# The node-side one-hot of a ball layer's edge stage: compared on VectorE from loaded ids, in place of a TensorE transpose and a ScalarE copy

## The diff under test

ScalarE no longer copies `hotT`, and TensorE no longer transposes `hot`. SyncE loads the destination ids of a pair from memory, as a row broadcast to all 128 partitions, into one of four buffers. VectorE compares them with the node number of each partition in the pair's window, and the result is `hotT`. `spread_hot` runs one pair ahead of the dot products; VectorE follows a second running window number for it. The two waits that bound `hot` to the transposes are replaced: TensorE's sum waits for `hot` itself, and ScalarE's `distances` has a wait of its own.

```diff
--- before.py
+++ after.py
@@ -123,6 +123,7 @@
     k.win_row = sb("win_row", [1, WPAIRS], I32)
     k.w2l, k.w2 = (sb(n, [P, DC, D], FP32) for n in ("w2l", "w2"))
     k.ones_r = sb("ones_r", [P, P], FP32R)
+    k.node_id = sb("node_id", [P, W], FP32)
     k.w13 = sb("w13", [P, DC, 2 * D], FP32)
     k.we3 = sb("we3", [P, 2 * D], FP32)
     k.br, k.bn, k.be, k.bias2, k.b2, k.gamma, k.beta = (
@@ -210,6 +211,7 @@
             @block.gpsimd
             def _(pool):
                 nc.gpsimd.iota(k.iota[:, :], [[1, P]], base=0, channel_multiplier=0, allow_small_or_imprecise_dtypes=True).then_inc(iotas, 1)
+                nc.gpsimd.iota(k.node_id[:, :], [[P, W]], base=0, channel_multiplier=1, allow_small_or_imprecise_dtypes=True).then_inc(iotas, 1)
                 nc.gpsimd.iota(part[:, :], [[1, 1]], base=0, channel_multiplier=1, allow_small_or_imprecise_dtypes=True).then_inc(iotas, 1)
                 nc.gpsimd.iota(tile_id[:, :], [[1, QT]], base=0, channel_multiplier=QT, allow_small_or_imprecise_dtypes=True).then_inc(iotas, 1)
                 nc.gpsimd.iota(step_row[:, :], [[1, SP_ // G], [0, G]], base=0, channel_multiplier=0, allow_small_or_imprecise_dtypes=True
@@ -231,7 +233,7 @@
                 nc.vector.memset(k.xs[:, W - 1, :], 0.0).then_inc(xs_zero, 1)
                 nc.vector.memset(k.ones[:, :], 1.0)
                 link(nc.vector.memset(k.agg[:, :, :], 0.0))
-                dve.wait_ge(iotas, 5)
+                dve.wait_ge(iotas, 6)
                 nc.vector.tensor_scalar(k.ident[:, :], k.iota[:, :], part[:, 0:1], None, ALU.is_equal)
 
                 dve.wait_ge(dst_loaded, 16)
@@ -941,6 +943,7 @@
         x_high = tmp("l2_x_high", [P, W, AW + 1], FP32R)
         x_low = tmp("l2_x_low", [P, W, AW + 1], FP32R)
         hotT = tmp("l2_hotT", [P, 4, G, P], FP32R)
+        ends = tmp("l2_ends", [P, HB, G, P], I32)
         scaled = tmp("l2_scaled", [P, 2, G, AW])
         junk = tmp("l2_junk", [P, 2, G, D])
         apart = tmp("l2_apart", [P, 2, G, P])
@@ -963,13 +966,13 @@
                 for w in range(W):
                     dve.wait_ge(x_split, w + 2)
                     nc.vector.tensor_tensor(x_low[:, w, 0:AW], k.xs[:, w, :], x_high[:, w, 0:AW].bitcast(FP32), ALU.subtract)
-        turn = [ctx.enter_context(nc.psum_tensor(f"l2_turn{j}", [P, G, D], FP32)) for j in range(2)]
         base = [ctx.enter_context(nc.psum_tensor(f"l2_base{j}", [P, G, 512], FP32)) for j in range(2)]
         seg = [ctx.enter_context(nc.psum_tensor(f"l2_seg{j}", [P, 512], FP32)) for j in range(2)]
         gathered = [sem(f"l2_gathered{j}") for j in range(RB)]
...
+        ends_in = [sem(f"l2_ends_in{j}") for j in range(HB)]
...
-             "idx_set", "issued", "hot_ready", "turned", "hotT_in", "expanded", "product_in", "apart_in", "dst2_in", "scaled_in", "summed", "added",
+             "idx_set", "issued", "hot_ready", "hotT_in", "expanded", "product_in", "apart_in", "dst2_in", "scaled_in", "summed", "added",
...
 
         def ticks(eng):
@@ -978,6 +981,18 @@
                 yield u, i, j, i * NH + j // HB, j % HB
 
         with nc.Block() as block:
+            @block.sync
+            def _(sp):
+                def load(u, p):
+                    wait(sp, hotT_in, u + 1 - HB)
+                    t = sp.value_load(k.tile_row[0:1, bass.DynSlice(u * G, 1)], min_val=0, max_val=T - G)
+                    sp.dma_start(ends[:, p, :, :], k.dst.rearrange("(o t e) -> o t e", o=1, e=P)[:, bass.DynSlice(t, G), :].broadcast_to([P, G, P])
+                                 ).then_inc(ends_in[p], 16)
+
+                for u, i, j, h, p in ticks(sp):
+                    load(u, p)
+                load(BALL_PAIRS, 0)
+
             @block.gpsimd
             def _(pool):
                 for u, i, j, h, _ in ticks(pool):
@@ -995,6 +1010,7 @@
                     set_indices(nc, k, idx, u, j, idx_set)
 
                 def distances(u, j):
+                    wait(act, hot_ready, u - 1)
                     for e in range(G):
                         last = nc.scalar.activation(apart[:, j % 2, e, :], k.iota[:, :], ACT.Abs, bias=col(k.rel_t, u * G + e), scale=-1.0)
                     last.then_inc(apart_in, 1)
@@ -1004,11 +1020,6 @@
 
                     act.wait_ge(apart_in, u + 1)
                     nc.scalar.activation(hot[:, j, :, :], apart[:, j % 2, :, :], ACT.Relu, bias=1.0, scale=-1.0).then_inc(hot_ready, 1)
-
-                def copy_hot(u, j):
-                    act.wait_ge(turned, u + 1)
-                    wait(act, expanded, u - 3)
-                    nc.scalar.activation(hotT[:, j % 4, :, :], turn[j % 2][:, :, 0:P], ACT.Copy).then_inc(hotT_in, 1)
 
                 def scale_rows(u, h, j):
                     act.wait_ge(factors_in, h + 1)
@@ -1034,18 +1045,14 @@
                 distances(0, 0)
                 distances(1, 1)
                 one_hot(0, 0)
-                copy_hot(0, 0)
                 distances(2, 2)
                 one_hot(1, 1)
-                copy_hot(1, 1)
                 distances(3, 3)
                 one_hot(2, 2)
                 for u, i, j, h, p in ticks(act):
                     if reached(u, LAG):
                         scale_rows(u - LAG, h + (p - LAG) // HB, (j - LAG) % RB)
                     one_hot(u + 3, (j + 3) % RB)
-                    copy_hot(u + 2, (j + 2) % RB)
-
                     distances(u + 4, (j + 4) % RB)
                     indices(u + AHEAD, (j + AHEAD) % RB)
                     if p == 2 and reached(u, HB):
@@ -1063,7 +1070,14 @@
             def _(dve):
                 before, after = Linked(dve, before_done, 15), Linked(dve, after_done, 6)
                 there = Windows(k, dve, LAG + 1)
+                ahead = Windows(k, dve, -1)
                 V = nc.vector
+
+                def spread_hot(u, h, j, w):
+
+                    dve.wait_ge(ends_in[j % HB], h * 16 + 16)
+                    wait(dve, expanded, u - 3)
+                    V.tensor_scalar(hotT[:, j % 4, :, :], ends[:, j % HB, :, :], col(k.node_id, w), None, ALU.is_equal).then_inc(hotT_in, 1)
 
                 def inner(u, i, j, e):
                     if e == 0:
@@ -1144,6 +1158,7 @@
                         link(V.scalar_tensor_tensor(f(fdst), f(gap), 1.0, f(g), ALU.add, ALU.mult))
                         V.tensor_tensor(f(fsrc), f(g), f(kb), ALU.mult).then_inc(factors_in, 1)
 
+                spread_hot(0, 0, 0, 0)
                 for u, i, j, h, p in ticks(dve):
                     def between(n):
 
@@ -1151,6 +1166,7 @@
                         if reached(u, back * HB):
                             small(part, n, h - back, (j // HB - back) % NH)
                     between(0)
+                    spread_hot(u + 1, h + (p + 1) // HB, (j + 1) % RB, ahead(u, j))
                     inner(u, i, j, 0)
                     between(1)
                     inner(u, i, j, 1)
@@ -1173,13 +1189,6 @@
                 mm = nc.tensor.matmul
                 here = Windows(k, pe, 0)
 
-                def turn_hot(u, j):
-                    pe.wait_ge(hot_ready, u + 1)
-                    wait(pe, hotT_in, u - 1)
-                    for e in range(G):
-                        last = nc.tensor.transpose(turn[j % 2][:, e, 0:P], hot[:, j, e, :], k.ident[:, :])
-                    last.then_inc(turned, 1)
-
                 def expand(u, j, w):
 
                     pe.wait_ge(hotT_in, u + 1)
@@ -1190,16 +1199,14 @@
                     last.then_inc(expanded, 1)
 
                 def segment(u, j):
+                    pe.wait_ge(hot_ready, u + 1)
                     pe.wait_ge(scaled_in, u * G + G)
                     wait(pe, added, u - 1)
                     for e in range(G):
                         last = mm(seg[j % 2][:, 0:AW], hot[:, j, e, :], scaled[:, j % 2, e, :], start=(e == 0), stop=(e == G - 1))
                     last.then_inc(summed, 1)
 
-                turn_hot(0, 0)
-                turn_hot(1, 1)
                 for u, i, j, h, p in ticks(pe):
-                    turn_hot(u + 2, (j + 2) % RB)
                     expand(u, j, here(u, j))
                     if reached(u, LAG):
                         segment(u - LAG, (j - LAG) % RB)
```

More of the change, by code:

```diff
@@ L969, in edges_ball @@
         gathered = [sem(f"l2_gathered{j}") for j in range(RB)]
-        (idx_set, issued, hot_ready, turned, hotT_in, expanded, product_in, apart_in, dst2_in, scaled_in, summed, added, squared, logq_in, root_in,
+        ends_in = [sem(f"l2_ends_in{j}") for j in range(HB)]
+        (idx_set, issued, hot_ready, hotT_in, expanded, product_in, apart_in, dst2_in, scaled_in, summed, added, squared, logq_in, root_in,
          z_in, logs_in, factors_in, before_done, after_done) = (sem("l2_" + n) for n in (
-             "idx_set", "issued", "hot_ready", "turned", "hotT_in", "expanded", "product_in", "apart_in", "dst2_in", "scaled_in", "summed", "added",
```

(1 more changed line is left out.)

## What the kernel has to compute

```python
src, dst = (edge_index[0], edge_index[1])
x_src = x[src]
x_dst = x[dst]
msg = logmap(x_src, x_dst, c)
msg = msg * edge_weight[:, None]
agg = jax.ops.segment_sum(msg, dst, num_segments=N)
```

## Where the time went without the edit

| | |
|---|---|
| Time, median of 3 runs | 4867.71 us (4855.47 to 4880.73) |
| Span of the profiled execution | 4857.2 us |
| Busy in the whole span | PE 80%, PEld 66%, DVE 68%, ACT 42%, POOL 54% |
| Busy in 100 us inside the changed stage (2800 to 2900 us) | PE 70.82, PEld 56.71, DVE 73.72, ACT 85.61, POOL 70.24 us |

### Its profile

One profiled execution on the slowest core, in us unless ns is written; L12 is line 12 of the kernel. 1 busy time (PEld: TensorE's weight loads), 2 busy tenths in 40 slices (PEclk: granted clock), 3 DMA queues, 4 the chain that ended last, 5 costly groups with the idle time before them and its releaser, 6 DMA issues. The chain is left out here.

```text
span 4857.2 us, 98590 instructions
## 1 busy us (share of the span) xinstructions
PE 3901.8 (80%) x19650; PEld 3218.2 (66%) x19651; DVE 3321.0 (68%) x10349; ACT 2048.2 (42%) x6323; POOL 2645.6 (54%) x2771
## 2 busy tenths in 40 slices
PE   4777777669999999967466777762599999999993
PEld 2444444448888888856355555551299999999993
DVE  3333333348888888888577777776388888888887
ACT  0000000112222222255688888886155555555552
POOL 5777777326666666610566766650144444554441
PEclk6666666889999999989799999996799999999996
DMA  4333333137777777700333333330266655656652
GB/s 132 104 105 105 105 104 105 41 94 212 213 212 212 213 212 211 213 22 0 94 97 94 99 97 97 96 83 1 78 173 171 171 171 171 173 170 172 172 172 65
DMA packets 355292, 635.32 MB, mean 131 GB/s; under 512 B 59461, under 2 KB 245709, under 8 KB 355157
## 3 DMA queue, kind: packets, MB, share of 16 engines
q0 software_dynamic: 149696, 437.90, 34.2%
q1 hardware_dynamic: 205461, 196.23, 12.1%
HBM read 620.83 MB, written 13.06 MB: 131 GB/s over the span
## 5 line engine op out<-in xcount | busy, mean ns | idle before, releaser
L369 DVE TENSOR_TENSOR agg<-agg,l_seg 128x257 f32 (+1 forms) x1332 | 554.9, 417 | 684.9 <-PE l_seg L417 545.2
L354 POOL DMA_INDIRECT l_rows<-p_table,l_idx x664 | 631.2, 951 | 662.0 <-ACT l_idx L345 557.6
L732 PE MATMUL l_prod<-we,l_attr 128*128 128x256 f32 x3984 | 924.6, 382 | 15.3 <-DMA l_attr<-in_ea 15.3
L354 POOL DMA_INDIRECT l_rows<-h_table,l_idx x664 | 684.8, 1031 | 359.4 <-ACT l_idx L345 247.3
L354 POOL DMA_INDIRECT l_rows<-x_table,l_idx x672 | 636.8, 948 | 366.3 <-ACT l_idx L345 188.5
L732 PEld LDWEIGHTS l_prod<-we,l_attr 128*128 128x128 f32 x3984 | 733.8, 190 | 106.0 <-DMA l_attr<-in_ea 15.7
L417 PE MATMUL l_seg<-l_rows,l_hot 128*128 128x257 f32 x1328 | 611.6, 609 | 227.9 <-DMA l_rows<-in_x,l_idx 214.3
L354 POOL DMA_INDIRECT l_rows<-in_x,l_idx x664 | 629.6, 948 | 219.2 <-issue 195.9
L417 PEld LDWEIGHTS l_seg<-l_rows,l_hot 128*128 128x128 f32 x1328 | 354.0, 294 | 485.2 <-issue 250.8
L1627 PE MATMUL l_p_core<-w,l_hidT 128*128 128x256 f32 x2656 | 626.9, 379 | 0.0
L1196 PE MATMUL l_seg<-l_scaled,l_hot 128*128 128x257 f32 x1344 | 401.8, 424 | 266.4 <-ACT l_scaled L1018 206.5
(11 more groups left out here) (309 smaller groups left out, 8046.1 us busy)
## 6 DMA issues: line engine op xcount, KB each, us to landing
l_attr<-in_ea SPq DMA_DIRECT2D x332, 384.0 KB
l_attr<-in_ea SPq DMA_DIRECT2D x666, 64.0 KB, 2.9
l_rows<-x_table,l_idx POOLq DMA_INDIRECT x672, 2.8
l_rows<-in_x,l_idx POOLq DMA_INDIRECT x664
l_rows<-h_table,l_idx POOLq DMA_INDIRECT x664
l_rows<-p_table,l_idx POOLq DMA_INDIRECT x664
p_table<-n_made SPq DMA_DIRECT2D x1, 5120.0 KB, 14.5
x_table<-xs SPq DMA_DIRECT2D x1, 2570.0 KB
```

The costliest lines, as they stand in the source:

```text
L354: nc.gpsimd.indirect_dma_start(rows[:, j, e, :], None, table, bass.IndirectOffsetOnAxis(idx[:, j, e:e + 1], 0)).then_inc(gathered[j], 16)
L369: nc.vector.tensor_tensor(at(k.agg, w, width), at(k.agg, w, width), seg[:, 0:width], ALU.add).then_inc(added, 1)
L732: last = mm(prod[j][:, e, :], attr[:, j, e, c, :], k.we[:, c, :], start=(c == 0), stop=(c == KC1 - 1))
```

## Measured

Run time went up by 2.2%.

| | before | after |
|---|---|---|
| Time, median of 4 runs | 4870.32 us (4855.47 to 4880.73) | 4970.98 us (4969.76 to 4978.83) |
| Span of the profiled execution | 4857.2 us | 4968.0 us |
| Gathers of the stage, first to last start | 2344.6 to 3258.7: 914.1 us | 2344.8 to 3369.9: 1025.1 us |

The kernel became slower: ratio 1.022, 95% interval 1.0199 to 1.0241. The spans differ by 110.8 us, and the changed stage by 111.0 us, so nothing outside it needs an explanation.

A forecast was written before the change was run, and what follows sets the result against it. VectorE was taken to bound the edge stage: 0.66 us of new work less 0.25 us of slack gives 0.41 us a pair, 138 us over 336 pairs; 4868 + 138 = 5006, stated as 5000 us, between 4915 and 5095.

The forecast's parts named there:

- VectorE already sets the pace: Edge stage of the ball layer, 336 pairs: VectorE, which receives the new work, is the engine to count, at 2.73 us a pair.
- what ScalarE and TensorE lose is no gain: Edge stage: a 367 ns copy per pair leaves ScalarE and two transposes leave TensorE; neither alone sets the pace.
- VectorE is occupied 2.48 of 2.73 us a pair: Edge stage: VectorE's real waits for TensorE are only 0.25 us a pair; other gaps are its own sequencer's time.
- the sum: Edge stage: 0.66 us of new VectorE work against 0.25 us of slack, 0.41 us more a pair, 138 us over 336.
- the compare of 128x256 costs 0.42 us: VectorE's new compare in each pair, estimated at 0.42 us from the addition of 128x257, which costs 423 ns.
- a second window costs 0.24 us a pair: VectorE's other running window in each pair, estimated at the 0.24 us of the addition's issue gap.
- the loads of ids stay hidden: Edge stage: the loads of ids run three pairs ahead and should stay hidden; no time was added.
- TensorE might lose its clock and then set the pace: Side risk in the edge stage: without transposes TensorE's clock drops from 9 tenths, making its pair longer than VectorE's.
- GpSimd could take over at 2.42 us a pair if gaps overlapped: Edge stage, strongest way to a faster kernel: compare's issue and VectorE's gaps overlap, about 4765 us; chance of faster 0.11.

## Afterwards

### Why the prediction was right, and where its terms were wrong

The forecast was 5000 us, between 4915 and 5095; 4970.98 us came. Its reasoning was that VectorE already sets the pace of the ball layer's edge stage, that it would get more work than it has slack, and that what ScalarE and TensorE lose is no gain. That held. The main cause of the measured outcome is issue time of VectorE, in which it waits for nothing that the profile shows: the second running window number, with the compare's operand addressed through it, accounts for about 70 of the 101 us. With the ids stored relative to their window once in the setup, so that VectorE compares with a fixed column, the kernel took 4895.48 us instead of 4970.98: 75.5 us less by the medians, 70 us by the ratios to the old kernel run beside each (1.0077 and 1.022), 67.5 us in the stage itself. Waits below are those of the 500 us from 2500 to 3000 us.

- That VectorE is occupied 2.48 of 2.73 us a pair, with 0.25 us of slack. Right in kind: its waits for TensorE fell from 46.5 us in 500 to 14.7. Of the 0.25 us, 0.16 was taken up, and 0.09 us a pair remained as waits; the sum had used all of it.
- That the compare of 128x256 costs 0.42 us. This step failed. The compare runs for 387 ns by the profile, but its values cost nothing where it stands: with only 128x8 values compared and the rest of `hotT` left at zero, the kernel took 4969.69 us, and with relative ids the whole and the cut compare took 4895.48 and 4895.37 us. The dot product came 0.24 us behind a small operation in the old kernel and comes 0.27 us behind the compare, whole or cut, and the compare executes in that time. What is left is the instruction's place: with relative ids it is 0.38 us from the last small operation to the dot product, against 0.24 in the old kernel, so 0.14 us. There VectorE's waits for TensorE fell from 0.25 to 0.10 us a pair, and an ordinary pair got only 0.03 us longer: the slack took the compare up. Moved behind the second dot product, where operations follow without a gap, the compare cost 0.27 us from its start to the next one's, and the kernel took 4967.62 us though the window's gap had gone.
- That a second window costs 0.24 us a pair, from the issue gap of the addition. Right: the gap ahead of the compare is 34.6 us in 162 pairs, 0.21 us, and leaving it out gave back 67.5 to 75.5 us, 0.20 to 0.22 us a pair over 336. The profile marks it as idle time named issue. The Trainium skill bears on why a busy count misses this (Perfetto Trace Analysis, DVE / Act Engine Instruction): the profiled time runs from the start of execution to the write's acknowledgement, and leaves out decode and the wait queue. This trace agrees: VectorE is busy 74.64 us in 100 and yet waits for other engines 14.7 us in 500. Whether the register instructions cost this or the operand read through a register was not separated.
- Not in the sum: the pair at the loop's turn grew by 1.25 us, from 6.12 to 7.37, which over 21 turns is 26 us. Added up from the traces, a pair gets 0.41 us at the compare's place (0.65 us from the last small operation to the dot product, by the medians, against 0.24), less 0.16 of slack, plus 0.08 for the turn spread over 16 pairs: 0.33 us, or 111 us over 336 pairs, as the stage measured. The forecast had 0.41 us and 138 us. Its compare was 0.28 us a pair too large; slack that was not all used and the turn left out worked against that. That the number came near is in part luck.
- That the loads of ids stay hidden. Right: with the loads added to the old kernel it took 4868.44 us, against 4860.60 for the old kernel run beside it, ratio 1.001 with an interval that holds 1 (0.9995 to 1.0024).
- That TensorE might lose its clock and then set the pace. The granted clock did fall, from 0.97 to 0.88 between 2800 and 2900 us, a mixture of TensorE's two levels, 1.2 and 2.4 GHz, with its busy time down from 70.82 to 65.25 us. It did not become the pace: VectorE's 14.7 us of waits for TensorE in 500 bound it to 30 us in the stage. With relative ids the clock was 0.85 in the same 100 us, and the stage was still 67.5 us shorter. With the transposes put back the time was 4974.01 us, and the clock 0.90; a full return of the clock was not tried.
- That GpSimd could take over at 2.42 us a pair if gaps overlapped. It did not: its waits for ScalarE's indices grew from 57.6 to 120.5 us in 500.

What is left open: with relative ids the kernel still takes 35 us more than the old one, and its stage 43.5 us more (957.6 us against 914.1). Of these, 0.03 us a pair is in the ordinary pairs, 9 us over 315; the rest, 34 us, lies at the loop's turns, where the pair takes 7.76 us instead of 6.12. Why the turn got longer was not tried.

### What to carry to other kernels

Count an engine's time as its span less its waits for others, not as its busy share: register instructions, moving addresses and waits between short operations can cost more than data, and here a running index was about 70 of 101 us, while the new operation's data was free. Set what is left against the slack: 0.14 us a pair fitted into 0.25. Before adding a running index to the engine that sets the pace, move it out of the loop into stored data. And ask of each place what hides what: behind an operation with a lead of its own an added operation's execution can be free, and in a run of back-to-back operations its register work can be; here neither of the two places tried hid both.

### What the runs showed that was not expected

The turn of VectorE's loop is a cost of its own: the gap ahead of the first operation (the one that makes `gap`) was 3.0 us on average in the old kernel, 3.1 us after (with a further 1.0 us of issue ahead of the first compare, where the window word is loaded), and 4.3 us with relative ids. VectorE's waits of that last kernel, from 2500 to 3000 us:

```profile
DVE l_gap L1112 <- issue: 47.0, 11, 4.8
DVE agg L379 <- issue: 37.9, 138, 0.9
```

47.0 us in 11 turns is 4.3 us a turn, though this kernel leaves out the second window's register instructions. The Trainium skill states (Runtime: NRT & Kernel Launch, Instruction fetch mechanics): "Branching breaks sequential prefetch." A branch out of the fetched pages then stops the engine for a transfer. A stop of 3 to 4 us at every turn agrees with that; that it is a fetch, no run here shows.

A compare of 128x256 integers and one of 128x8 let the dot product behind them start equally late, 0.27 us. The dot product also came 0.24 us behind a small operation where there was no compare, so the larger compare fits into a lead that goes with the dot product; what that lead is made of was not tested.
